# Load order, per-tile LayerNorm and the split of the first two weight chunks at the start of a decoder layer

## The chip, the cores and the metric

The program runs on the 8 cores of one Trainium2 chip. Each core computes one 128-token tile of the output of one batch element, and the cores exchange nothing. The metric is the time of the slowest core, in microseconds (us).

## The reference, cut to what matters

One pre-LayerNorm decoder layer on x of shape (2, 512, 1024), in f32:

```
x = x + attn(layernorm(x))          # 32 heads of 32, rotary positions, softmax, Wo
x = x + matmul(fake_quant(layernorm(x)), fake_quant(ctx))
x = x + ffn(layernorm(x))           # gate, up, down of width 2752, each with a rank-16 term
layernorm(x) = (x - mean) / sqrt(var + 1e-5)
```

The change touches only the start: layernorm(x) for the four token tiles of the core's batch element, and the first products with Wv.

## The kernel before, in words

**Tiles and chunks.** A core needs all four 128x1024 tiles of x of its batch element (tile 0 is its own, in `xres`; tiles 1 to 3 in `xtile`), since keys and values cover all 512 tokens. The weights come in chunks of 128x2048 f32 (1 MB). Chunks 0 and 1 are the two halves (over the 1024 inputs) of the first half of Wv; chunks 2 and 3 are Wq, 4 and 5 the second half of Wv, 6 and 7 Wq again, then keys, Wo and the FFN.

**Three products for one.** Each f32 operand is split in a high part, rounded to fp32r (`w_hi`, `xT_hi`), and a low part, what the rounding left (`base_lo`, `xT_lo`). A projection of chunk c for tile t is 12 matmuls (`product`, L488 to L498): 4 of high by high (part 0), 4 of x low by w high (part 1), 4 of x high by w low (part 2).

**The path of one tile.** VectorE takes the statistics (`load_stats`, L1310), ScalarE the square root (`root`, L871), VectorE finishes rstd with a Newton step (`norm_root`, L1144). Then VectorE normalises even tiles (L1176) and ScalarE odd ones (L881), TensorE turns the tile with 8 transposes into two PSUM banks (`turn_x`, L509), ScalarE copies the high part out (`x_high`, L884) and VectorE computes the low part (`x_low`, L1179). Before the change the scalar steps of tiles 0 and 1, and of 2 and 3, are done as pairs on 128x2 operands.

**The path of a chunk.** A DMA brings it in, one engine rounds it (chunk 0: VectorE, L1328; others: ScalarE, L858), one engine subtracts (`split_low`). For chunks 0 and 1 that is GpSimd (L1080).

**What sets the order.** All five instruction streams are written out by hand, each engine runs its own stream strictly in order, and semaphores tie them. All loads are issued by SyncE from one queue (L435 on). TensorE first runs 140 matmuls on a tile of ones (`keep_warm`, L648), then turns tiles 0 and 1, and projects tiles 0 and 1 with chunks 0 and 1, then tiles 2 and 3 (L661 to L673); after that come chunks 2 to 7 (L674), and the attention.

Of the kernel before, what the change touches and what calls it, by code (L numbers as in the profile page):

```python
# [18 lines left out]
F32 = mybir.dt.float32  # L19
# [3 lines left out]
ALU = mybir.AluOpType  # L23
# [4 lines left out]
P = 128  # L28
# [6 lines left out]
HALF = 512  # L35
# [58 lines left out]
LOW = ["G" if c < 2 or O0 <= c < NATT else "V" for c in range(NCH)]  # L94
# [31 lines left out]
WARM = (140, 20, 65)  # L126
# [24 lines left out]
UNITS = [(0, 0), (0, 1), (1, 0), (1, 1), (0, 2), (0, 3), (1, 2), (1, 3)]  # L151
# [34 lines left out]
def build_program(nc):  # L186
# [140 lines left out]
    tab_loaded, quant_loaded = sem("tab_loaded"), sem("quant_loaded")  # L327
# [60 lines left out]
    with block:  # L388
        @block.sync
        def _(sp):  # L390
# [44 lines left out]
            for t in range(KC):  # L435
# [41 lines left out]
        def _(pe):  # L477
# [178 lines left out]
            pe.wait_ge(tab_loaded, 16)  # L656
            turn_x(0)
            slot = 0

            turn_x(1)  # L660
            for pair in ((0, 1), (2, 3)):  # L661
                for c in range(2):
                    for t in pair:
                        pe.wait_ge(x_hi_made, 2 * t + PROJ[c][2] + 1)
                        weights_hi(c)
                        project(c, t, (0,))
                        pe.wait_ge(x_lo_made, 2 * t + PROJ[c][2] + 1)
                        project(c, t, (1,))
                for c in range(2):
                    for t in pair:  # L670
                        project(c, t, (2,))
                    if pair[0] == 0:
                        turn_x(2 + c)  # L673
# [177 lines left out]
        def _(act):  # L851
# [144 lines left out]
            root(3, KC)  # L996
# [23 lines left out]
            root(4, KC + 1)  # L1020
# [53 lines left out]
        def _(pool):  # L1074
            def split_low(c):

                if LOW[c] == "G":
                    pool.wait_ge(*high_count(c))
                    n = width(c)
                    nc.gpsimd.tensor_tensor(low(c)[:, 0:n], raw(c)[:, 0:n], w_hi[:, c % NW, 0:n].bitcast(F32),  # L1080
                                            ALU.subtract).then_inc(low_made["G"], 1)

# [23 lines left out]
            for c in range(2):  # L1106
                split_low(c)
# [8 lines left out]
        def _(dve):  # L1116
# [27 lines left out]
            def norm_root(k, n, m=1, factor=1.0):  # L1144


                at = slice(n, n + m)
                for i in range(n, n + m):
                    last = nc.vector.bn_aggr(mv[:, i, :], stats[:, i, :, :].rearrange("p h c -> p (h c)"))
                last.then_inc(ln_var, 1)  # L1150
                dve.wait_ge(ln_var, k)
# [4 lines left out]
                if m == 1:
                    nc.vector.scalar_tensor_tensor(out=newt[:, at], in0=rstd[:, at], scalar=var[:, at], in1=rstd[:, at],
                                                   op0=ALU.mult, op1=ALU.mult)
                    link(nc.vector.tensor_scalar(dev[:, at], rstd[:, at], -0.5, factor, ALU.mult, ALU.mult))
                else:  # L1160
                    link(nc.vector.tensor_tensor(newt[:, at], rstd[:, at], rstd[:, at], ALU.mult))
                    link(nc.vector.tensor_tensor(newt[:, at], newt[:, at], var[:, at], ALU.mult))
                    link(nc.vector.tensor_scalar(newt[:, at], newt[:, at], -0.5, 1.5, ALU.mult, ALU.add))

            def norm_scale(n, m=1):
                return nc.vector.tensor_tensor(rstd[:, n:n + m], rstd[:, n:n + m], newt[:, n:n + m], ALU.mult)
# [399 lines left out]
```

## Time and profile before

| | us |
|---|---|
| median of 3 runs | 322.23 |
| lowest, highest of them | 312.36, 324.40 |
| the profiled execution | 311.95 |
| its span on the slowest core (core 4) | 310.2 |
| spans of the eight cores | 307.7 to 310.2 |

The profile describes one execution, on its slowest core unless another is named. Times inside it count from the first instruction of that core; 1.75 us of the profiled execution's time lie outside that span. PE is TensorE's matmul stream, PEld its weight loads, DVE VectorE, ACT ScalarE, POOL GpSimd, SP SyncE. A row of the timeline merges instructions of one line that follow one another: start, time from the first start to the last end, engine, line, operation, count, and in brackets how long the engine had been idle and who released it.

### The profile page before, as it was taken

The page shows a single profiled execution, that of the slowest core. Times are in us where ns is not written, and L with a number is a line of the kernel's source. Part 1 is how long each engine was busy: PE and PEld are TensorE (multiplying, and loading weights), DVE is VectorE, ACT ScalarE, POOL GpSimd, SP SyncE. Part 2 cuts the span into 40 slices and gives each one's busy share as a digit, 9 for nine tenths or more (in the row PEclk, how much of TensorE's full clock was granted, in tenths as well). Part 3 has the DMA queues.
Part 4 walks back from the last instruction along what each step waited for, and adds up shares of the span by engine and source line. Part 5 has one row for each costly group of instructions (what it writes and reads, how often), then busy time and mean ns, then how long its engine had stood idle before and what let it go on. Part 6 is the DMA issues. An engine that isn't in the chain of part 4 may idle for free.

```text
span 310.2 us, 4771 instructions; the slowest of 8 cores (307.7 to 310.2 us)
## 1 busy us (share of the span) xinstructions
PE 293.7 (95%) x1825; PEld 235.4 (76%) x1825; DVE 242.4 (78%) x351; ACT 193.0 (62%) x270; POOL 54.3 (18%) x38
## 2 busy tenths in 40 slices
PE   8698999999999999899979998999999999999995
PEld 8686888888866767667748764788798888989972
DVE  2696898677588788878778779899898998987611
ACT  1425966778656547756767665478687877866310
POOL 0091180033111011745643000000000000000000
PEclk9999999999999999999998999999999999999995
DMA  6999079366960030056059879956999999960001
GB/s 145 309 355 340 36 223 315 114 230 174 271 233 0 2 135 3 0 189 186 0 189 296 331 227 303 350 175 202 314 333 277 381 330 299 328 238 0 0 2 68
DMA packets 16662, 61.29 MB, mean 198 GB/s; under 512 B 1440, under 2 KB 6240, under 8 KB 12544
## 3 DMA queue, kind: packets, MB, share of 16 engines
q1 hardware_dynamic: 16640, 60.99, 60.8%
q8 instruction: 15, 0.25, 0.3%
q14 instruction: 7, 0.06, 0.1%
HBM read 60.46 MB, written 0.52 MB: 197 GB/s over the span
## 4 chain that ended last, share of the span: by engine, by line
PE 62%; DVE 24%; DMA 5%; issue 4%; ACT 3%; SPq 1%; POOL 0%; DVEq 0%; ACTq 0%
PE bank L496 30%; PE bank L827 12%; PE bank L535 6%; DMA xtile<-x 5%; DVE neg_max L1246 3%; PE bank L616 3%; DVE pT_lo L1251 3%; PE bank L565 2%; DVE ext_lo L1129 2%; PE bank L576 2%; DVE base_lo L1137 2%; DVE k_rot L1213 2%; PE bank L593 2%; DVE bank L1215 2%; DVE bank L1220 1%
## 5 line engine op out<-in xcount | busy, mean ns | idle before, releaser
L1129 DVE TENSOR_TENSOR ext_lo<-ext_raw,w_hi 128x2048 fp32r<-128x2048 f32 (+2 forms) x19 | 42.5, 2243 | 5.4 <-ACT w_hi L858 5.2
L858 ACT ACTIVATE w_hi<-base_raw 128x2048 fp32r<-128x2048 f32 (+1 forms) x20 | 38.4, 1923 | 11.4 <-DMA base_raw<-watt 5.3
L1129 DVE TENSOR_TENSOR base_lo<-base_raw,w_hi 128x2048 fp32r<-128x2048 f32 (+1 forms) x18 | 41.1, 2293 | 5.0 <-ACT w_hi L858 4.5
L858 ACT ACTIVATE w_hi<-ext_raw 128x2048 fp32r<-128x2048 f32 (+2 forms) x19 | 35.7, 1878 | 6.7 <-PE bank L778 3.7
L926 ACT ACTIVATE pT_hi<-bank 128x512 f16<-128x512 f32 x32 | 19.2, 599 | 27.8 <-PE bank L576 27.7
L1251 DVE SCALAR_TENSOR_TENSOR pT_lo<-bank,pT_hi 128x512 f16<-128x512 f32 x32 | 22.0, 686 | 9.3 <-ACT pT_hi L926 9.2
L920 ACT ACTIVATE prob<-bank,neg_max 128x512 f32<-128x512 f32 x32 | 21.7, 684 | 5.1 <-DVE neg_max L1246 4.9
L1246 DVE TENSOR_REDUCE neg_max<-bank 128x1 f32<-128x512 f32 x32 | 20.5, 683 | 5.0 <-PE bank L565 5.0
L496 PE MATMUL bank<-w_hi,x3T_hi 128*128 128x512 f32 (+1 forms) x88 | 24.0, 394 | 0.3 <-ACT x3T_hi L1024 0.3
L496 PE MATMUL bank<-w_hi,x3T_lo 128*128 128x512 f32 (+1 forms) x88 | 23.4, 388 | 0.0
L496 PE MATMUL bank<-w_hi,xT_hi 128*128 128x512 f32 x80 | 22.0, 396 | 1.2 <-DVE w_hi L1328 1.2
L1089 POOL TENSOR_TENSOR base_lo<-base_raw,w_hi 128x512 fp32r<-128x512 f32 x16 | 20.5, 1322 | 10.1 <-ACT w_hi L867 10.1
L496 PE MATMUL bank<-w_hi,xT_lo 128*128 128x512 f32 x80 | 21.8, 394 | 0.0
L576 PEld LDWEIGHTS bank<-tab_sb,prob 128*128 128x128 f32 x128 | 15.0, 143 | 7.9 <-issue 5.8
L1102 POOL TENSOR_TENSOR vp<-rope,vp 128x512 bf16<-128x512 f32 x8 | 14.1, 1769 | 36.4 <-DVE vp L1237 36.4
L576 PE MATMUL bank<-tab_sb,prob 128*128 128x128 f32 x128 | 20.5, 284 | 0.0
L496 PE MATMUL bank<-base_lo,xT_hi 128*128 128x512 f32 x80 | 20.4, 393 | 0.0
L593 PE MATMUL bank<-vp,pT_hi 128*128 128x96 bf16 x128 | 14.8, 209 | 4.9 <-DVE pT_lo L1251 4.9
L496 PEld LDWEIGHTS bank<-w_hi,x3T_lo 128*128 128x128 f32 x88 | 16.5, 188 | 3.5
L1097 POOL TENSOR_TENSOR k_rot<-k_rot,rope_k_sb 128x512 f32<-128x512 f32 x8 | 10.3, 1284 | 49.8 <-DVE k_rot L1213 49.8
L496 PEld LDWEIGHTS bank<-w_hi,xT_hi 128*128 128x128 f32 x80 | 14.8, 188 | 4.6 <-ACT xT_hi L887 1.4
L496 PEld LDWEIGHTS bank<-w_hi,x3T_hi 128*128 128x128 f32 x88 | 15.9, 189 | 3.2 <-issue 0.5
(190 smaller groups left out, 640.5 us busy)
## 6 DMA issues: line engine op xcount, KB each, us to landing
base_raw<-watt SPq DMA_DIRECT2D x12, 1024.0 KB, 9.6
ext_raw<-wgu SPq DMA_DIRECT2D x12, 1024.0 KB, 11.3
base_raw<-wgu SPq DMA_DIRECT2D x8, 1024.0 KB, 11.2
ext_raw<-wdown SPq DMA_DIRECT2D x7, 1040.0 KB, 12.6
base_raw<-wdown SPq DMA_DIRECT2D x4, 1040.0 KB, 13.0
c_raw<-ctx SPq DMA_DIRECT2D x8, 512.0 KB, 6.8
base_raw<-watt SPq DMA_DIRECT2D x8, 512.0 KB, 7.4
gb_raw<-gu_b SPq DMA_DIRECT2D x5, 384.0 KB, 8.6
```

The costliest lines, as they stand in the source:

```text
L496: last = pe.matmul(dst, s(k), w[:, k, :], start=(start and part == 0 and k == 0), stop=(stop and part == 2 and k == KCH - 1))
L535: last = pe.matmul(bank[g % 2][:, :], w[:, k, P * (g % 2):P * (g % 2 + 1)], x[:, k, :], start=(j == 0), stop=(j == len(steps) - 1))
L576: last = pe.transpose(bank[p_bank(i)][:, c * P:(c + 1) * P], prob[:, i % NPROB, c * P:(c + 1) * P], ident)
L593: last = pe.matmul(dst[:, 0:n], part[:, i % NPT, c * P:(c + 1) * P], vp[i // HH][:, c, i % HH, 0:n], start=(c == 0 and n == 3 * HD), stop= ...
L827: last = pe.matmul(bank[D_BANK[j]][:, 0:cols], h[0:rows, b % 2, m, :], w[0:rows, at:at + cols], start=(b == 0 and m == 0 and n == 0), stop ...
L858: nc.scalar.activation(w_hi[:, c % NW, 0:width(c)], raw(c)[:, 0:width(c)], ACT.Copy).then_inc(w_hi_made, 1)
L920: nc.scalar.activation(prob[:, i % NPROB, :], bank[S_BANK[i % 2]][:, :], ACT.Exp, bias=neg_max[:, i:i + 1], accum_out=sums[:, i:i + 1]).th ...
L926: nc.scalar.activation(pT_hi[:, i % NPT, :], bank[p_bank(i)][:, :], ACT.Copy, scale=P_SCALE).then_inc(p_hi_made, 1)
L1089: last = nc.gpsimd.tensor_tensor(low(c)[:, cols], raw(c)[:, cols], w_hi[:, c % NW, cols].bitcast(F32), ALU.subtract)
L1129: nc.vector.tensor_tensor(low(c)[:, 0:n], raw(c)[:, 0:n], w_hi[:, c % NW, 0:n].bitcast(F32), ALU.subtract).then_inc(low_made["V"], 1)
L1246: nc.vector.tensor_reduce(neg_max[:, i:i + 1], bank[S_BANK[i % 2]][:, :], AX.X, ALU.max, negate=True).then_inc(max_made, 1)
L1251: nc.vector.scalar_tensor_tensor(out=pT_lo[:, i % NPT, :], in0=bank[p_bank(i)][:, :], scalar=P_SCALE, in1=pT_hi[:, i % NPT, :], op0=ALU.mu ...
```

## The change

- **Loads.** Tile 0, the 128x128 identity alone, chunk 0 in two halves, tile 1, chunk 1 in two halves, tiles 2 and 3, and only then the rest of the table. The first half of a chunk has a semaphore of its own (`half_loaded`).
- **LayerNorm.** Each tile gets its own chain of scalar steps (`norm_root` for one column).
- **High parts.** ScalarE rounds the first half of chunk 0 and both halves of chunk 1, VectorE the second half of chunk 0.
- **Low parts.** VectorE subtracts chunks 0 and 1 in quarters, the first quarter between two steps of a tile's norm chain. GpSimd has no part in it any more.
- **TensorE.** 90 matmuls on ones in place of 140; then tile 0 turned and projected with both chunks, 15 more on ones, tile 1 turned and projected, and so on tile by tile. The product with a chunk's second half waits on its own.

```diff
-LOW = ["G" if c < 2 or O0 <= c < NATT else "V" for c in range(NCH)]
+LOW = ["G" if O0 <= c < NATT else "V" for c in range(NCH)]
-WARM = (140, 20, 65)
+WARM = (90, 20, 65, 15)
-UNITS = [(0, 0), (0, 1), (1, 0), (1, 1), (0, 2), (0, 3), (1, 2), (1, 3)]
+UNITS = [(0, 0), (0, 1), (1, 0), (1, 1), (0, 2), (1, 2), (0, 3), (1, 3)]
...
-                if t == 1:
-                    sp.dma_start(tab[:, :], tab_in).then_inc(tab_loaded, 16)
-                    load_chunk(0)
-                    load_chunk(1)
+            load_x(0)
+            sp.dma_start(ident, tab_in[:, 0:P]).then_inc(ident_loaded, 16)
+            load_halves(0)
+            load_x(1)
+            load_halves(1)
+            load_x(2)
+            load_x(3)
+            sp.dma_start(tab[:, P:], tab_in[:, P:]).then_inc(tab_loaded, 16)
             load_chunk(2)
...
+                        if c < 2 and part == 0 and k == KCH // 2:
+                            weights_hi(c)
...
+            def project_high(c, t):
+
+                pe.wait_ge(x_hi_made, 2 * t + PROJ[c][2] + 1)
+                pe.wait_ge(half_made, c + 1)
+                project(c, t, (0,))
+                pe.wait_ge(x_lo_made, 2 * t + PROJ[c][2] + 1)
+                project(c, t, (1,))
...
+            project_high(0, 0)
+            project_high(1, 0)
+            keep_warm(WARM[3], 3)
             turn_x(1)
+            project_high(0, 1)
+            project_high(1, 1)
+            project(0, 0, (2,))
+            project(0, 1, (2,))
+            turn_x(2)
+            project_high(0, 2)
+            project_high(1, 2)
+            project(1, 0, (2,))
+            project(1, 1, (2,))
+            turn_x(3)
+            project(0, 2, (2,))
+            project(1, 2, (2,))
+            project_high(0, 3)
+            project_high(1, 3)
+            project(0, 3, (2,))
+            project(1, 3, (2,))
...
-            for c in range(2):
-                split_low(c)
...
             load_stats(0)
+            tile_scales(0)
+            cols = slice(KCH * HALF // 2, KCH * HALF)
+            dve.wait_ge(raw_loaded[raw_slot(0)], 16)
+            nc.vector.tensor_copy(w_hi[:, 0, cols], raw(0)[:, cols]).then_inc(first_hi_made, 1)
+            x_low(0)
             load_stats(1)
+            tile_scales(1, lambda: split_low_quarter(0, 0))
+            for j in range(1, 4):
+                split_low_quarter(0, j)
...
```

On ScalarE the order now is this; `dev` is the square root of a tile, `xtile_99` is tile 1, `xtile_101` tile 3, `base_raw_72` chunk 0 and `base_raw_74` chunk 1. Before:

```order
3 L874 ACTIVATE dev<-mv,eps 128x2 [waits ln_var]
4 L881 ACTIVATE xtile_99<-xtile_99,shift,rstd 128x512 [waits ln_rstd]
5 L881 ACTIVATE xtile_99<-xtile_99,shift,rstd 128x512
6 L887 ACTIVATE xT_hi<-bank 128x4x128 [waits x_turned] x4
7 L858 ACTIVATE w_hi<-base_raw_74 128x2048 [waits raw_loaded_b1]
8 L874 ACTIVATE dev<-mv,eps 128x2 [waits ln_var]
9 L881 ACTIVATE xtile_101<-xtile_101,shift,rstd 128x512 [waits ln_rstd]
```

Now, the same stretch of ScalarE's stream:

```order
3 L903 ACTIVATE dev<-mv,eps 128x1 [waits ln_var]
4 L969 ACTIVATE w_hi<-base_raw_72 128x1024 [waits half_loaded0]
5 L916 ACTIVATE xT_hi<-bank 128x4x128 [waits x_turned] x2
6 L969 ACTIVATE w_hi<-base_raw_74 128x1024 [waits half_loaded1]
7 L969 ACTIVATE w_hi<-base_raw_74 128x1024 [waits raw_loaded_b1]
8 L903 ACTIVATE dev<-mv,eps 128x1 [waits ln_var]
9 L910 ACTIVATE xtile_99<-xtile_99,shift,rstd 128x512 [waits ln_rstd]
10 L910 ACTIVATE xtile_99<-xtile_99,shift,rstd 128x512
11 L916 ACTIVATE xT_hi<-bank 128x4x128 [waits x_turned] x2
```

The square root and the normalisation of tile 1, which stood ahead of chunk 1's rounding, stand behind both of its halves.

On TensorE the stretch behind the warm-up; `xtile_98` is tile 0. Before:

```order
7 L514 MATMUL bank<-tab_sb,xtile_99 128x128 [waits ln_x_by_scalar]
8 L514 MATMUL bank<-tab_sb,xtile_99 128x128 x3
9 L514 MATMUL bank<-tab_sb,xtile_99 128x128 [waits ln_x_by_scalar]
10 L514 MATMUL bank<-tab_sb,xtile_99 128x128 x3
11 L496 MATMUL bank<-w_hi,xT_hi 128x512 [waits first_hi_made,x_hi_made]
12 L496 MATMUL bank<-w_hi,xT_hi 128x512 x3
13 L496 MATMUL bank<-w_hi,xT_lo 128x512 [waits x_lo_made]
```

Now, from the first product on:

```order
11 L511 MATMUL bank<-w_hi,xT_lo 128x512 [waits x_lo_made]
12 L511 MATMUL bank<-w_hi,xT_lo 128x512 x3
13 L511 MATMUL bank<-w_hi,xT_hi 128x512 [waits half_made,x_hi_made]
14 L511 MATMUL bank<-w_hi,xT_hi 128x512
15 L511 MATMUL bank<-w_hi,xT_hi 128x512 [waits w_hi_made]
16 L511 MATMUL bank<-w_hi,xT_hi 128x512
17 L511 MATMUL bank<-w_hi,xT_lo 128x512 [waits x_lo_made]
18 L511 MATMUL bank<-w_hi,xT_lo 128x512 x3
19 L666 MATMUL bank<-ones 128x128 x15
20 L529 MATMUL bank<-tab_sb,xtile_99 128x128 [waits ln_x_by_scalar]
```

Tile 0's products with both chunks (the rows from 13 on are chunk 1) now stand ahead of the turning of tile 1.

## Rows read from the trace of the kernel before

**Rows 1.** The page, core 4: share of TensorE's and GpSimd's time, TensorE in 40 slices.
```profile
PE 293.7 (95%) x1825; PEld 235.4 (76%) x1825; DVE 242.4 (78%) x351; ACT 193.0 (62%) x270; POOL 54.3 (18%) x38
...
PE   8698999999999999899979998999999999999995
```

**Rows 2.** Cores: span and mean granted clock.
```profile
core 4: 310.2 us, clock 0.980
core 5: 308.9 us, clock 0.980
```

**Rows 3.** Chain that ended last, core 4: start, us, what.
```profile
21.39 2.91 issue
...
29.99 27.71 PE bank L496 x120
```

**Rows 4.** Timeline of TensorE, core 4, first 41 us.
```profile
12.10 1.94 PE L514 MATMUL bank<-tab_sb,xtile 128*128 128x128 f32 x16 [1.43 <-DVE xtile L1176]
15.23 1.16 PE L496 MATMUL bank<-w_hi,xT_hi 128*128 128x512 f32 x4 [1.19 <-DVE w_hi L1328]
...
26.14 1.12 PE L514 MATMUL bank<-tab_sb,xtile 128*128 128x128 f32 x8 [1.50 <-DVE xtile L1176]
...
37.23 3.83 PE L496 MATMUL bank<-base_lo,xT_hi 128*128 128x512 f32 x16
40.90 1.10 PE L496 MATMUL bank<-w_hi,xT_hi 128*128 128x512 f32 x4
```

**Rows 5.** Timeline of the other engines, core 4.
```profile
6.29 0.69 DVE L1142 BATCH_NORM_STATS2 stats<-xres 128x6 f32<-128x512 f32 x1 [1.57 <-DMA xres<-x]
...
12.96 2.03 ACT L887 ACTIVATE xT_hi<-bank 128x512 fp32r<-128x512 f32 x4
...
15.16 9.19 POOL L1080 TENSOR_TENSOR base_lo<-base_raw,w_hi 128x2048 fp32r<-128x2048 f32 x2 [14.72 <-DVE w_hi L1328]
...
16.56 1.93 ACT L858 ACTIVATE w_hi<-base_raw 128x2048 fp32r<-128x2048 f32 x1 [1.57 <-DMA base_raw<-watt]
...
21.04 0.30 ACT L874 ACTIVATE dev<-mv,eps 128x2 f32<-128x2 f32 x1 [2.55 <-DVE mv L1149]
21.04 3.35 DVE L1152 TENSOR_SCALAR shift<-mv 128x2 f32<-128x2 f32 x1
...
25.67 1.52 ACT L881 ACTIVATE xtile<-xtile,shift,rstd 128x512 f32<-128x512 f32 x2 [4.33 <-DVE shift L1320]
...
41.59 1.91 ACT L858 ACTIVATE w_hi<-base_raw 128x2048 fp32r<-128x2048 f32 x1
```

**Rows 6.** Timeline, core 4: a norm chain of one column, later in the kernel.
```profile
198.23 0.16 DVE L1155 RECIPROCAL rstd<-dev 128x1 f32<-128x1 f32 x1 [0.18 <-ACT dev L874]
...
199.12 1.00 DVE L1176 TENSOR_SCALAR xn<-xres,mv,rstd 128x512 f32<-128x512 f32 x2
```

**Rows 7.** Stretches of core 4: busy times, granted clock, DMA share, GB/s.
```profile
15.00:25.00 10.00, 9.41 (x40) 7.44 (x40) 9.20 (x16) 2.22 (x2) 9.19 (x2) 1.00 1.01 336
```

**Rows 8.** Groups by shape, core 4: the two ScalarE splits.
```profile
L858 ACT ACTIVATE w_hi<-base_raw 128x2048 fp32r<-128x2048 f32 x16 | 30.6, 1917 | 8.5 <-DMA base_raw<-watt 5.3 <-PE bank L778 2.2 <-PE bank L496 0.8
L867 ACT ACTIVATE w_hi<-base_raw 128x512 fp32r<-128x512 f32 x28 | 17.2, 634 | 0.0
```

**Rows 9.** Timeline, core 3: when chunk 0 was there.
```profile
12.21 1.23 DVE L1328 CAST w_hi<-base_raw 128x2048 fp32r<-128x2048 f32 x1 [0.27 <-DMA base_raw<-watt]
```

**Rows 10.** Timeline, core 5: its first matmuls with chunk 2.
```profile
39.40 1.10 PE L496 MATMUL bank<-w_hi,xT_hi 128*128 128x512 f32 x4
```

**Rows 11.** Timeline, core 4: four transposes at either clock.
```profile
162.30 1.11 PE L576 MATMUL bank<-tab_sb,prob 128*128 128x128 f32 x4
165.04 0.60 PE L576 MATMUL bank<-tab_sb,prob 128*128 128x128 f32 x4
```

**Rows 12.** Stretches, core 4: where the clock fell (columns as in rows 7).
```profile
158.00:161.40 3.40, 1.68 (x16) 1.05 (x16) 2.88 (x6) 3.39 (x9) 0.87 (x2) 1.00 0.95 296
161.40:165.00 3.60, 3.60 (x21) 2.64 (x18) 2.74 (x6) 2.22 (x6) 3.60 (x4) 0.53 1.01 309
```

More of the change, by code:

```diff
@@ L326, in build_program @@
     x_loaded = [[sem(f"x_loaded{t}_{h}") for h in range(2)] for t in range(KC)]
-    tab_loaded, quant_loaded = sem("tab_loaded"), sem("quant_loaded")
+    ident_loaded, tab_loaded, quant_loaded = sem("ident_loaded"), sem("tab_loaded"), sem("quant_loaded")
+    half_loaded, half_made = [sem(f"half_loaded{c}") for c in range(2)], sem("half_made")
     c_loaded = [sem(f"c_loaded{i}") for i in range(NCR)]
@@ L433, in load_gu_b, with load_halves, load_x @@
                 sp.dma_start(gb_raw[b % 2][:, :, 0:n], gu_b[:, :, b * HALF:b * HALF + n]).then_inc(gb_loaded[b % 2], 16)
-            for t in range(KC):
+            def load_halves(c):
+                half = KCH * HALF // 2
+                for i, loaded in enumerate((half_loaded[c], raw_loaded[raw_slot(c)])):
+                    sp.dma_start(raw(c)[:, half * i:half * (i + 1)],
+                                 watt[c][:, 2 * i:2 * (i + 1), :].rearrange("p k c -> p (k c)")).then_inc(loaded, 16)
+            def load_x(t):
                 for h in range(2):
@@ L935, in _, with split_half @@
             nc.scalar.activation(warm[:, 0:1], warm[:, 1:2], ACT.Sqrt)
-            root(1, 0, 2)
+            def split_half(c, i):
+                act.wait_ge(raw_loaded[raw_slot(c)] if i else half_loaded[c], 16)
+                cols = slice(KCH * HALF // 2 * i, KCH * HALF // 2 * (i + 1))
+                nc.scalar.activation(w_hi[:, c, cols], raw(c)[:, cols], ACT.Copy).then_inc(w_hi_made if i else half_made, 1)
+            root(1, 0)
+            split_half(0, 0)
+            x_high(0)
+            split_half(1, 0)
+            split_half(1, 1)
+            root(2, 1)
             normalise(1)
-            x_high(0)
             x_high(1)
-            split_high(1)
-            root(2, 2, 2)
+            act.wait_ge(ident_loaded, 16)
+            nc.scalar.activation(ident_b[:, :], ident, ACT.Copy)
+            root(3, 2)
+            x_high(2)
+            root(4, 3)
             normalise(3)
-            act.wait_ge(tab_loaded, 16)
-            nc.scalar.activation(ident_b[:, :], ident, ACT.Copy)
-            x_high(2)
             x_high(3)
@@ L993, in _ @@
                     nc.scalar.activation(warm[:, 0:1], warm[:, 1:2], ACT.Sqrt)
-            root(3, KC)
+            root(KC + 1, KC)
             for h in range(2):
@@ L1142, in norm_stats, with norm_root @@
                 return nc.vector.bn_stats(stats[:, n, h, :], src[:, h * HALF:(h + 1) * HALF])
[L1144 to L1151, printed above, removed]
+            def norm_root(n, factor=1.0, meanwhile=None):
+                at = slice(n, n + 1)
+                nc.vector.bn_aggr(mv[:, n, :], stats[:, n, :, :].rearrange("p h c -> p (h c)")).then_inc(ln_var, 1)
+                dve.wait_ge(ln_var, n + 1)
                 nc.vector.tensor_scalar(shift[:, at], mv[:, at, 0], -1.0, None, ALU.mult)
                 link(nc.vector.tensor_scalar(var[:, at], mv[:, at, 1], EPS, None, ALU.add))
-                dve.wait_ge(ln_dev, k)
+                if meanwhile:
+                    meanwhile()
+                dve.wait_ge(ln_dev, n + 1)
                 link(nc.vector.reciprocal(rstd[:, at], dev[:, at]))
[L1156 to L1166, printed above, removed]
+                nc.vector.scalar_tensor_tensor(out=newt[:, at], in0=rstd[:, at], scalar=var[:, at], in1=rstd[:, at],
+                                               op0=ALU.mult, op1=ALU.mult)
+                link(nc.vector.tensor_scalar(dev[:, at], rstd[:, at], -0.5, factor, ALU.mult, ALU.mult))
             def norm_step(n, dst):
```

57 lines of the change are left out of this document (20 added, 37 removed).

## The prediction

> **What bounds the kernel now.** I read the page first: TensorE's matmul stream is busy 95% of the span, and of the 40 slices only the second (6), one in the attention (7) and the last (5) fall below 8 tenths [rows 1]. So a gain at the start must be an earlier start of a dense TensorE stream. The chain of waits says what holds it: a piece called issue of 2.91 us from 21.39, and from 29.99 on nothing but TensorE for 27.71 us [rows 3]. The timeline gives TensorE's own holes on core 4 [rows 4]: first transposes at 12.10, first product at 15.23 (it waited for chunk 0's high part), a hole of 1.50 us ahead of 26.14, and, as the chain says, none between 29.99 and the 40.90 at which chunk 2 begins. All that the change touches lies ahead of that last moment, which I call the hand-over. If it moves by x us and nothing behind it catches up, the end moves by x.
>
> The hole ahead of 26.14 has a plain cause [rows 5]: a two-column VectorE instruction that began at 21.04 took 3.35 us and ended when GpSimd's two splits (15.16 to 24.35) did. The change takes GpSimd out of this stretch, and this stall with it.
>
> **Loads.** Before, chunk 1 is there at 16.5 on core 4, when ScalarE begins it [rows 5]. By then the queue has carried tiles 0 and 1 (1.05 MB), the table (0.23) and two chunks (2.10), 3.37 MB. In the change chunk 1's second half is preceded by the same, except that only the identity (0.07 MB) of the table goes ahead: 3.21 MB. The 0.16 MB saved are 0.5 us at 336 GB/s [rows 7], so that half lands at about L = 16.0. Bounds: core 3 had chunk 0, 2.33 MB into the queue, by 12.2 [rows 9]; the other 0.88 MB at 336 GB/s would end at 14.8. Core 4 rounded chunk 0 only after its own landing, just ahead of GpSimd's 15.16 [rows 5], with 1.23 us of rounding in between, so about 1.7 us later than core 3; the same scatter upward gives 17.7. I take 16.0, since what decides is bytes, and the bytes ahead of this half hardly change. By 1.7 us per half chunk or tile pair, the first half of chunk 1 is there at 14.3, tile 1 at 12.6, chunk 0 at 9 and 11.
>
> **Tile 0.** Its statistics end at 6.98 [rows 5]. A one-column chain takes 0.89 us from the reciprocal to the normalisation [rows 6] and about 0.65 ahead of it (aggregate, root): normalisation at 8.55, transposes at 9.1 instead of 12.10, three us gained. First product at about 10.7 instead of 15.23. But this head start has only 8 matmuls with chunk 0 to run (3.7 us with chunk 1's), at 0.23 us each (16 in 3.67 us, 37.23 to 40.90 [rows 4]). Then TensorE waits for chunk 1: first half rounded at 15.4, second at 17.1. It ends tile 0 at about 18.5, runs 15 matmuls on ones, 1.0 us, and stands before tile 1 at 19.5. The 15 cost nothing, since tile 1 is later still.
>
> **Tile 1, the step that decides.** ScalarE's stream now holds tile 1's square root behind both halves of chunk 1 (the order shown above), although tile 1 itself has been there since 12.6. So from L on: rounding 128x1024, 1.06 us, interpolated between 0.63 for 512 columns and 1.92 for 2048 [rows 8]; the root 0.30 [rows 5]; reciprocal to the end of the scalar steps 0.89 [rows 6] plus one more small step, 0.20; ScalarE's first normalised half 0.81 (two take 1.52 [rows 5]); four transposes until ScalarE may copy, 0.86 (12.10 to 12.96 [rows 4, 5]); that copy 0.6 (four in 2.03 [rows 5]); semaphore steps between them, 0.3 in all. The sum is 5.0 us: TensorE starts tile 1's products at 21.0. Before, at 21.0, core 4 had run 5.8 us of products and both transposes; now it has run 3.7 us of products and both transposes. The head start is spent, and 2.1 us more are missing.
>
> **From there to the hand-over.** Left are 80 matmuls (48 of high parts for tiles 1 to 3, 32 of low parts), 80 x 0.23 = 18.4 us. Two tiles to turn at 1.12 with the last one's tail [rows 4], about 1.04 without it: 2.1. Waits: tile 2's high copy is needed at once after its transposes, 0.86 + 0.6 - 1.04 = 0.4; its low part comes behind four quarters of VectorE work, about 0.2; tile 3's second half about 0.1. Together 21.2, hand-over at 42.3 instead of 40.90: 1.4 us later on core 4. The 1.50 us hole that goes is already in this: without it the loss would be 2.9. VectorE's added work, eight quarters and two more norm chains, fits: chunk 0's low part is ready near 20.4 and first needed at 24.7, chunk 1's near 28.4 and needed at 31.9. If that cover were gone, each late quarter would cost about 0.7.
>
> **Behind the hand-over.** ScalarE now ends tile 3's copy near 36.1, 6.2 us ahead of the hand-over; before it ended at about 30.7, 10.2 ahead. It has the same list up to chunk 4's rounding, which before began at 41.59 [rows 5] with 1.5 us of waits for TensorE on the way. Its slack shrinks to about nothing, so I add 0.1 us, and 1.0 as the bound.
>
> **Which core.** The hand-over now hangs on L, which is nearly one time for all cores. Cores 4 and 5 have 310.2 - 40.90 = 269.3 and 308.9 - 39.40 = 269.5 us behind it [rows 2, 10]. With L some 0.2 later on one of them, the slowest ends at 42.5 + 269.5 + 0.1 = 312.1, against 310.2: 1.9 us later. The profiled execution took 311.95, 1.75 more than its span, so the same execution would take 313.9, a ratio of 1.006. The median shown is 322.23; the same ratio gives 324.2. The three runs shown lie 12 us apart, so which of them a median falls on moves it more than the change does.
>
> **The clock.** Between the end of 90 warm-up matmuls (before, 140 in under 10 us; now near 7.3) and 21.0, TensorE is busy only in pieces. Later in this kernel, a piece where it was busy 1.68 of 3.40 us was followed by a stretch granted 0.53 of the 2.4 GHz, mostly the 1.2 GHz level [rows 12], and four transposes took 1.11 instead of 0.60 us [rows 11]. The Trainium skill (TensorE: Matmul & The Clock Gate, HAM oscillation) says that waits for transfers between short bursts let the gate close again and that the next burst then starts at half clock; by it this change, which makes the start a row of such bursts, would lose. The trace agrees in that one place; from 15 to 25 us the granted clock was 1.00 right behind holes of 1.43 and 1.19 us [rows 4, 7].
>
> **The rivals.**
> - *Loads come early.* L = 14.8, as core 3's chunk 0 suggests. Hand-over 41.1, end 311 at most: between 0.5 us faster and 0.8 slower, 312.5 for the execution, 322.8 on the median. Against it: before, that same core got chunk 1 no earlier than the others. Chance 0.2.
> - *The head start pays.* Were tile 1's root not held by chunk 1, for instance if ScalarE's halves are shorter or tile 1's chain mostly overlaps them, TensorE would run from 10.7 nearly dense: 96 x 0.23 = 22.1 plus three turned tiles 3.1 make 35.9, 5 us less than 40.90. Half of that is the most I allow while chunk 1 lands near 16: 309.5 for the execution, 319.7 on the median. The order on ScalarE speaks against it. Chance 0.08. Even all 5 us are 1.6%.
> - *The clock falls* between 7.3 and 21 and stays down until the stream is dense. The 6 matmuls of tile 0 behind L then take 2.6 instead of 1.4 us, the 15 on ones 2.0 instead of 1.0, the transposes 0.5 more, so tile 1 starts 2.7 later, and a further dense stretch of 3.6 us at about 0.53 costs 1.7 more. Together 4.4 on top of 1.9: 318.3 for the execution, 328.8 on the median, just over 2%. It decides only if the low clock outlasts the start of tile 1; if it ends earlier it costs under 2 us. Chance of the whole 0.05.
> - *It is absorbed*: some later wait swallows the delay and the ratio is 1.000 to 1.003, 322.7. For it: on the chain behind 81 us ScalarE and VectorE take turns with TensorE. Against: those waits hang on TensorE's own products. Chance 0.1.
>
> **How the numbers follow.** My forecast has 0.57. A run of this kernel can be told from no change by about 2%, 6 us. Faster by that needs more than the whole stream can give: 0.02. Slower by it needs the clock, or L beyond 20: 0.04. The rest, 0.94, is within 2%. On the median the terms' own range is 319.7 to 328 (L at 17.7 adds 1.7 to 324.2, ScalarE's bound 0.9, a short low clock the rest); because the lowest run shown is 312.36 and a median may fall there, the range goes down to 311.
>
> **What would show it.** Right: transposes of tile 0 near 9.1, a TensorE hole of about 2 us before chunk 1's first product, tile 1's root on ScalarE directly behind the second half's rounding, tile 1's products near 21.0, no 3 us VectorE instruction, hand-over near 42.3. Wrong: tile 1's root ahead of 16, the hand-over before 40, a granted clock under 1.00 in the first 30 us, or a hole in TensorE between 42 and 58.

## The result and the profile after

The changed kernel took 1.0124 of the time of before, 95% interval 1.0087 to 1.0161: slower, by more than the forecast's 1.006. Medians: 327.11 us (8 runs, 315.55 to 330.01) against 322.58 (8 runs, 312.0 to 325.04). The profiled execution took 316.38 us, 4.4 more than that of before. Some executions of either kernel show one die, or both, at a lower granted clock and run some per cent longer; the ratios leave these out, and e6, e7, e8 and e11 had no others (the kernel before beside them took 328.37 us), so they have no interval and are read ahead of 24 us alone.

The page of after (core 2, the slowest). In the 40 slices of TensorE the third, 15.7 to 23.6 us, is now 6 and was 9 [rows 1]; in the line of the granted clock the second and third are 8 and 7. From the fourth on, both lines read much as before:

```profile
PE 295.5 (94%) x1788; PEld 236.0 (75%) x1790; DVE 245.7 (78%) x369; ACT 194.3 (62%) x274; POOL 45.1 (14%) x36
...
PE   8669999999998999989979998999999999999995
...
PEclk9879999999999999999997999999999999999995
```

The cores, which answer to [rows 2]; core 2 ends last:

```profile
core 2: 314.3 us, clock 0.971
...
core 4: 311.7 us, clock 0.976
core 5: 312.5 us, clock 0.965
```

TensorE's timeline of core 4, which answers to [rows 4]:

```profile
8.74 1.04 PE L529 MATMUL bank<-tab_sb,xtile 128*128 128x128 f32 x8
12.09 1.20 PE L511 MATMUL bank<-w_hi,xT_hi 128*128 128x512 f32 x4 [2.31 <-ACT xT_hi L916]
13.12 1.73 PE L511 MATMUL bank<-w_hi,xT_lo 128*128 128x512 f32 x4
16.93 2.35 PE L511 MATMUL bank<-w_hi,xT_hi 128*128 128x512 f32 x4 [2.08 <-ACT w_hi L969]
19.08 1.64 PE L511 MATMUL bank<-w_hi,xT_lo 128*128 128x512 f32 x4
20.56 1.01 PE L666 MATMUL bank<-ones 128*128 128x128 bf16 x15
21.41 1.04 PE L529 MATMUL bank<-tab_sb,xtile 128*128 128x128 f32 x8
22.70 1.20 PE L511 MATMUL bank<-w_hi,xT_hi 128*128 128x512 f32 x4 [0.25 <-ACT xT_hi L916]
...
43.56 1.10 PE L511 MATMUL bank<-w_hi,xT_hi 128*128 128x512 f32 x4
```

The reader is to see four things. Tile 0 is turned at 8.74 and its first product starts at 12.09 instead of 15.23. There are two holes, 2.31 us ahead of that first product and 2.08 us ahead of the first product with chunk 1. The same four x-low products take 1.73 and 1.64 us here and 1.08 later. And tile 1's products start at 22.70, so the hand-over is at 43.56 instead of 40.90.

ScalarE and VectorE on that core, which answer to [rows 5] and [rows 6]: the landings of chunk 0's first half (10.50) and chunk 1's second (16.95), tile 1's root behind it, and the norm chain that waits for this root. The 3.35 us instruction of VectorE is gone.

```profile
10.50 1.06 ACT L969 ACTIVATE w_hi<-base_raw 128x1024 fp32r<-128x1024 f32 x1 [4.42 <-DMA base_raw<-watt]
...
16.95 1.06 ACT L969 ACTIVATE w_hi<-base_raw 128x1024 fp32r<-128x1024 f32 x1 [0.17 <-DMA base_raw<-watt]
17.92 0.28 ACT L903 ACTIVATE dev<-mv,eps 128x1 f32<-128x1 f32 x1
...
18.23 0.17 DVE L1185 RECIPROCAL rstd<-dev 128x1 f32<-128x1 f32 x1 [2.20 <-ACT dev L903]
19.13 1.52 ACT L910 ACTIVATE xtile<-xtile,shift,rstd 128x512 f32<-128x512 f32 x2 [0.94 <-DVE shift L1343]
```

Stretches of core 4 (columns as in [rows 7]). The last three numbers are granted clock, DMA share, GB/s. Before, the clock was 1.00 in every stretch up to 60 us on every core, and 6 to 9 us had 288 GB/s on this core.

```profile
6.00:9.00 3.00, 3.00 (x49) 3.00 (x48) 1.61 (x6) 0.08 (x1) 0.00 (x0) 1.00 0.83 186
...
12.00:16.00 4.00, 2.76 (x8) 1.59 (x8) 3.90 (x9) 0.80 (x3) 0.00 (x0) 0.68 1.01 313
16.00:20.00 4.00, 3.07 (x7) 2.05 (x8) 1.70 (x8) 2.89 (x5) 0.00 (x0) 0.50 1.06 372
20.00:24.00 4.00, 3.75 (x32) 3.00 (x31) 2.23 (x5) 1.94 (x4) 0.00 (x0) 0.97 1.02 319
```

The chain on core 2, which answers to [rows 3]: a load holds it until 17.9, and then TensorE itself.

```profile
6.10 11.80 DMA base_raw<-watt
...
19.03 2.42 PE bank L511 x6
21.46 1.62 PE bank L666 x15
...
24.26 5.77 PE bank L511 x24
```

Below, four moments are given as means over the eight cores of a profile: L (ScalarE begins to round the second half of chunk 1, or the whole of it in kernels that round it in one piece), the start of tile 1's first product, the hand-over (chunk 2's first matmul), and the span behind it.

| kernel | L | tile 1's products | hand-over | rest | ratio, 95% |
|---|---|---|---|---|---|
| before | 16.54 | | 40.14 | 268.5 | |
| after | 17.14 | 23.28 | 44.13 | 268.7 | 1.0124 (1.0087 to 1.0161) |
| e1: clock kept up | 17.49 | 22.26 | 43.10 | 269.5 | 1.0109 (1.0084 to 1.0135) |
| e12: clock kept up, tile 1's root first, no 15 on ones | 17.14 | 21.03 | 41.88 | 268.9 | 1.0105 (1.004 to 1.017) |
| e13: whole chunks, the change's order of loads, ScalarE and TensorE reordered | | 19.0 | 41.64 | 268.8 | 1.0047 (1.0012 to 1.0082) |
| e14: tile 1 loaded ahead of chunk 0, new VectorE order too | 15.9 | | 39.55 | 268.7 | 0.9984 (0.9956 to 1.0013) |

The rest is the same within 1 us, so the change's loss of 4.0 us lies ahead of the hand-over. On the slowest core it is 314.3 - 310.2 = 4.1 us.

### The profile page after: what moved, and what is told of

The parts are those of the page before. It is cut to its first block, busy times and chain, and to the rows that moved or that the text cites. A ratio compares the mean times of both kernels' runs of the same rounds, so it can differ in the third digit from the quotient of the medians.

```text
span 314.3 us, 4725 instructions; the slowest of 8 cores (311.6 to 314.3 us)
## 1 busy us (share of the span) xinstructions
PE 295.5 (94%) x1788; PEld 236.0 (75%) x1790; DVE 245.7 (78%) x369; ACT 194.3 (62%) x274; POOL 45.1 (14%) x36
## 4 chain that ended last, share of the span: by engine, by line
PE 53%; DVE 22%; DMA 12%; ACT 7%; issue 3%; SPq 2%; DVEq 0%; ACTq 0%
PE bank L511 22%; PE bank L856 12%; DMA base_raw<-watt 8%; DMA c_raw<-ctx 4%; PE bank L550 4%; DVE neg_max L1268 3%; PE bank L631 3%; DVE pT_lo L1273 3%; PE bank L580 2%; DVE ext_lo L1158 2%; PE bank L591 2%; DVE base_lo L1168 2%; PE bank L608 2%; ACT q L944 2%; DVE k_rot L1235 2%
## 5 line engine op out<-in xcount | busy, mean ns | idle before, releaser
L1158 DVE TENSOR_TENSOR ext_lo<-ext_raw,w_hi 128x2048 fp32r<-128x2048 f32 (+2 forms) x19 | 42.5, 2242 | 5.4 <-ACT w_hi L887 5.2
L887 ACT ACTIVATE w_hi<-base_raw 128x2048 fp32r<-128x2048 f32 (+1 forms) x19 | 36.4, 1922 | 11.4 <-DMA base_raw<-watt 5.5
L511 PE MATMUL bank<-w_hi,xT_hi 128*128 128x512 f32 x80 | 23.1, 409 | 5.9 <-ACT xT_hi L916 3.4
L511 PE MATMUL bank<-w_hi,xT_lo 128*128 128x512 f32 x80 | 23.4, 417 | 0.0
L511 PEld LDWEIGHTS bank<-w_hi,xT_hi 128*128 128x128 f32 x80 | 14.8, 191 | 10.7 <-ACT xT_hi L916 4.2
L511 PEld LDWEIGHTS bank<-w_hi,xT_lo 128*128 128x128 f32 x80 | 16.0, 200 | 3.8
L511 PEld LDWEIGHTS bank<-w_hi,x3T_hi 128*128 128x128 f32 x88 | 15.9, 189 | 3.2 <-issue 0.5
## 6 DMA issues: line engine op xcount, KB each, us to landing
base_raw<-watt SPq DMA_DIRECT2D x10, 1024.0 KB, 10.7
```

Source lines behind the costliest of these rows:

```text
L887: nc.scalar.activation(w_hi[:, c % NW, 0:width(c)], raw(c)[:, 0:width(c)], ACT.Copy).then_inc(w_hi_made, 1)
L1158: nc.vector.tensor_tensor(low(c)[:, 0:n], raw(c)[:, 0:n], w_hi[:, c % NW, 0:n].bitcast(F32), ALU.subtract).then_inc(low_made["V"], 1)
```

## The experiments

### Keeping the clock up: e1

```diff
-WARM = (90, 20, 65, 15)
+WARM = (110, 20, 65, 15)
+            keep_warm(24, 3)
             project_high(0, 0)
+            keep_warm(45, 3)
             project_high(1, 0)
```

> Edit: the changed kernel with more matmuls on ones: 110 instead of 90 at the start, 24 between tile 0's transposes and its first product, 45 ahead of chunk 1's first product. Nothing else. In the changed kernel's trace the granted clock was 0.5 between 12 and 20 us on core 4, and tile 1's products began 5.8 us after chunk 1's second half had landed (16.9 to 22.7), where my sum had 5.0. Theory 'clock': with the holes filled the granted clock stays at 1.00 in the first 25 us, the six matmuls behind the landing, the 15 on ones and the hand-over to chunk 2 come 0.8 to 1.5 us earlier, and the ratio to the kernel before falls from 1.012 to 1.008 or 1.009. Theory 'loads alone': the landing and the ScalarE order behind it set everything, the clock costs nothing, and the ratio stays at 1.012.

Measured: granted clock 1.00 on seven cores (core 4: 0.77 and 0.81 between 12 and 20 us), hand-over 43.10, 1.03 earlier than after; chunk 1 landed 0.35 later. From L to tile 1's products it is 4.77 us instead of 6.14. TensorE on core 6:

```profile
18.42 0.73 PE L511 MATMUL bank<-w_hi,xT_hi 128*128 128x512 f32 x2 [0.46 <-ACT w_hi L971]
18.99 1.09 PE L511 MATMUL bank<-w_hi,xT_lo 128*128 128x512 f32 x4
19.92 1.01 PE L666 MATMUL bank<-ones 128*128 128x128 bf16 x15
20.77 1.04 PE L529 MATMUL bank<-tab_sb,xtile 128*128 128x128 f32 x8
22.06 1.20 PE L511 MATMUL bank<-w_hi,xT_hi 128*128 128x512 f32 x4 [0.25 <-ACT xT_hi L918]
```

The clock was worth 1.4 us from L on (6.14 - 4.77). It is not the whole loss, and the ratio shows little of it: 1.0109, where the theory had 1.008 to 1.009, lies inside the interval of after. TensorE has no hole here but for half a us: its own row behind L, the 15 on ones in it, now leads to tile 1.

### Tile 1's root ahead of chunk 1's rounding: e2, e6

```diff
             x_high(0)
+            root(2, 1)
             split_half(1, 0)
             split_half(1, 1)
-            root(2, 1)
             normalise(1)
```

> Edit: on ScalarE tile 1's square root stands ahead of chunk 1's first half instead of behind its second half; tile 1's normalisation stays where it was. Theory 'order': VectorE then has the scalar steps done long before chunk 1 lands, tile 1's normalisation follows the second half's rounding directly, and its products begin about 1.4 us earlier (0.28 root, 0.9 VectorE steps, 0.2 small step and semaphore); hand-over 1.4 us earlier, ratio about 1.008. Theory 'TensorE is late anyway' (clock low, the products of tile 0 and the 15 on ones take until 21.4): the transposes can start only when these are done, and the gain is 0.3 us or less, ratio 1.011 to 1.012.

e2 gave 1.0159 (1.0129 to 1.019), hand-over 44.13, as after; the clock was low again (0.50 to 0.66 on every core in at least one of the stretches from 12 to 16 and 16 to 20 us). e6 is e1's edit and this one together:

> The changed kernel with the extra throw-away matmuls that kept the clock up (e1) and with tile 1's root ahead of the second half of chunk 1 on ScalarE (e2). Theory A (the order on ScalarE gates tile 1 once the clock is up): normalising begins about 1.0 us earlier, tile 1's products about 0.8 us earlier than in e1 (hand-over mean 42.3 against 43.10), ratio near 1.008. Theory B (TensorE is late in any case, since it still owes tile 0's part of chunk 1): hand-over within 0.3 of 43.1, ratio 1.011.

On the seven cores with a clock of 1.00 tile 1's products start 4.75 us behind L, as in e1. On core 6 of e6 the normalising starts 1.25 us earlier than in e1 (19.49 there), and nothing follows from it, since ScalarE's copy then waits 1.63 us for TensorE:

```profile
15.44 0.30 ACT L905 ACTIVATE dev<-mv,eps 128x1 f32<-128x1 f32 x1 [2.78 <-DVE mv L1180]
...
18.24 1.51 ACT L912 ACTIVATE xtile<-xtile,shift,rstd 128x512 f32<-128x512 f32 x2
21.37 1.08 ACT L918 ACTIVATE xT_hi<-bank 128x512 fp32r<-128x512 f32 x2 [1.63 <-PE bank L529]
```

So ScalarE's order, which the prediction called the step that decides, does not decide: theory B. It is a near thing: on core 6 of e1 the first half of tile 1 was normalised at about 20.3 (an estimate, 19.49 and the 0.81 for half of it), 0.5 us before TensorE came to its transposes at 20.77.

### The 15 matmuls on ones: e12

```diff
-            keep_warm(WARM[3], 3)
             turn_x(1)
```

(from e6)

> e6 (clock kept up, tile 1's root first) without the 15 matmuls on ones between tile 0's part of chunk 1 and tile 1's transposes. Theory A (with the clock up, TensorE's own row behind chunk 1's second half is what tile 1 waits for, and the 15 stand in it): tile 1's products start 0.8 us earlier, at the landing of the half plus 3.9 instead of 4.75 us, hand-over about 42.3 where the clock is 1.00. Theory B (tile 1's chain over ScalarE and VectorE is as late): the start moves by under 0.3 us.

Measured: tile 1's products at L + 3.89 (e6: 4.75 at full clock), hand-over 41.88. Theory A: 0.86 us, with the root moved first. With the root behind chunk 1, where the change has it, ScalarE would be next in 0.5 us, so there the 15 are worth about 0.5 (an estimate from the 0.5 us above). Core 6:

```profile
19.66 1.03 PE L529 MATMUL bank<-tab_sb,xtile 128*128 128x128 f32 x8
20.94 1.20 PE L511 MATMUL bank<-w_hi,xT_hi 128*128 128x512 f32 x4 [0.25 <-ACT xT_hi L917]
```

### Halves and wholes: e11, e8

e11 is the kernel before with chunks 0 and 1 loaded as two halves each, in the old order:

```diff
-                    load_chunk(0)
-                    load_chunk(1)
+                    load_halves(0)
+                    load_halves(1)
...
```

> The kernel before with one thing of the change: chunks 0 and 1 loaded as two halves each (4 KB rows), in the old order of loads, all else as it was. Theory A (packet size): chunk 1's rounding on ScalarE starts about 1.0 us later than the 16.25 to 16.84 of the kernel before, hand-over mean 40.1 + 0.5 to 1.0, ratio 1.002 to 1.003. Theory B (order or start-up): chunk 1 within 0.3 us of before, ratio 1.000.

ScalarE began chunk 1 at 17.75 (mean) instead of 16.54, 1.2 us later; the rate from 6 to 9 us was 221 to 251 GB/s instead of 288 to 314, and from 9 to 12 us 220 to 270 instead of 309 to 328. A stretch of core 6 of e11, and the rounding in its timeline; before, this core had 297 GB/s in that stretch at a DMA share of 0.92, and rounded at 16.45:

```profile
6.00:9.00 3.00, 3.00 (x58) 3.00 (x56) 1.57 (x3) 0.00 (x0) 0.00 (x0) 1.00 0.93 251
```

```profile
17.63 1.91 ACT L868 ACTIVATE w_hi<-base_raw 128x2048 fp32r<-128x2048 f32 x1 [2.79 <-DMA base_raw<-watt]
```

Theory A: halves slow the queue, in the old order of loads too. The hand-over of cores 6 and 7 (clock 1.00 until 60 us) was 40.78 and 41.40 against 40.06 and 39.66. The median was 328.75 against 328.37, 1.0012 without an interval.

e8 is e1 with whole chunks:

```diff
-            load_halves(0)
+            load_chunk(0)
...
-            load_halves(1)
+            load_chunk(1)
...
```

> e1 with chunks 0 and 1 each loaded by one issue in rows of 8 KB instead of two in rows of 4 KB; ScalarE's two roundings of each stay. Theory A (4 KB packets take as long as 8 KB ones, so the halves slow the queue between 6 and 9 us): the rate in 6 to 9 us is 290 GB/s or more instead of 150 to 230, chunk 1's second half is rounded from about 16.6 instead of 17.5 (mean of the cores), hand-over mean 42.2, 0.9 under e1, ratio 1.008. Theory B (the slow stretch is all cores reading the same chunk at once, or start-up in itself): the rate stays under 240 GB/s, the rounding within 0.3 of 17.5, hand-over 43.1 or, since chunk 0's first half now waits for the whole, the same.

The rate in 6 to 9 us rose to 256 to 283 GB/s (A wanted 290; the chip is that of e11), and chunk 1 was there at 16.50, 1.0 us earlier than its second half in e1. But tile 1's products started at 22.23, in e1 at 22.26. Both roundings now wait for the whole, 2.00 us in a row, and end when the second half's did. Core 6:

```profile
16.41 2.00 ACT L971 ACTIVATE w_hi<-base_raw 128x1024 fp32r<-128x1024 f32 x2 [3.24 <-DMA base_raw<-watt]
```

Halves cost a us in the queue and give it back in the rounding. I was right on the cause and wrong on what mending it is worth. That the length of the rows (4 KB instead of 8) and not the number of issues slows the queue was not told apart.

### GpSimd's stall by itself: e5

The kernel before, with chunks 0 and 1 subtracted by VectorE, chunk 0 behind x's low parts and chunk 1 behind the norm chain of tiles 2 and 3.

```diff
-LOW = ["G" if c < 2 or O0 <= c < NATT else "V" for c in range(NCH)]
+LOW = ["G" if O0 <= c < NATT else "V" for c in range(NCH)]
...
```

> Edit: the kernel before with one part of the change: chunks 0 and 1 are subtracted on VectorE (whole, 2.3 us each), chunk 0 behind tile 1's low part and chunk 1 behind tile 2's normalisation; GpSimd has no work there. Theory 'the GpSimd stall was on the path': the 3.35 us VectorE instruction at 21.04 takes 0.2, and against it stand 2.3 us of subtraction ahead of tile 2's statistics, so tile 2's transposes come 0.5 to 1.3 us earlier and the ratio is 0.996 to 0.999. Rival: VectorE is now the late one (statistics wait behind the subtraction) and the ratio is 1.000 to 1.004.

Ratio 0.9999 (0.9978 to 1.0021), hand-over 40.49. The stalled instruction is gone, but its hole has only moved: on core 4, TensorE now waits 1.10 us for the subtraction itself.

```profile
26.26 2.13 PE L496 MATMUL bank<-base_lo,xT_hi 128*128 128x512 f32 x8 [1.10 <-DVE base_lo L1129]
```

On the eight cores this hole is 1.10 to 1.55 us; the one it replaces was 0.61 to 1.50. So the 1.50 us hole of [rows 4] was not there to be had by handing GpSimd's work to VectorE in this place; another place on VectorE was not tried.

### Chunk 0 for both tiles first: e3, e7, e13

e3 multiplies tiles 0 and 1 by chunk 0 ahead of anything of chunk 1, and rounds chunk 1 later:

```diff
             project_high(0, 0)
-            project_high(1, 0)
-            keep_warm(WARM[3], 3)
             turn_x(1)
             project_high(0, 1)
-            project_high(1, 1)
             project(0, 0, (2,))
             project(0, 1, (2,))
+            project_high(1, 0)
+            project_high(1, 1)
...
```

> Edit: tile 1 is normalised (ScalarE) and turned (TensorE) while chunk 1 is still on its way, and TensorE runs chunk 0's products with tiles 0 and 1, low parts too, ahead of all of chunk 1's; the 15 matmuls on ones are gone. Loads as in the changed kernel. Theory 'the head start has too little work': TensorE gets 3.7 us of products (chunk 0 with tile 1, chunk 0's low parts) that do not need chunk 1; hand-over 2 to 4 us earlier than in the changed kernel, near that of before (40.9 on core 4) or up to 1 us ahead; ratio 0.998 to 1.005. Theory 'loads bound it': the hand-over stays within 1 us of the changed kernel's (43.6 on core 4), ratio 1.010 or more.

1.0183 (1.0143 to 1.0222), hand-over 43.94. TensorE's stream starts earlier, but at the low clock. Two stretches of core 4, and in its timeline four products that take 1.20 at full clock:

```profile
16.00:20.00 4.00, 1.97 (x8) 1.57 (x8) 2.76 (x9) 2.92 (x5) 0.00 (x0) 0.50 1.07 391
20.00:24.00 4.00, 3.92 (x10) 3.11 (x11) 3.80 (x10) 1.99 (x5) 0.00 (x0) 0.58 1.00 338
```

```profile
20.08 2.08 PE L511 MATMUL bank<-w_hi,xT_hi 128*128 128x512 f32 x4 [0.17 <-ACT xT_hi L915]
```

Its hand-over is no later than after's, its ratio is 0.6% higher; that part is not explained. e7 adds throw-away matmuls:

```diff
-WARM = (90, 20, 65, 15)
+WARM = (110, 20, 65, 15)
+            keep_warm(24, 3)
             project_high(0, 0)
+            keep_warm(45, 3)
             turn_x(1)
```

> The changed kernel with tile 1 normalised, turned and multiplied by chunk 0 ahead of anything of chunk 1 (e3), and with the throw-away matmuls. e3 alone started its dense stream at 19.2 to 20.3 us, but at half clock. Theory A (clock and order together hide the gain): granted clock 1.00 throughout, dense stream from about 18.5, hand-over mean 41.5 to 42.0 (2 us ahead of the 43.9 of e3), ratio 1.004 to 1.006. Theory B (landing times gate it): tile 1's low parts or chunk 1 are late next, hand-over near 43, ratio 1.010.

On the five cores that kept a clock of 1.00 tile 1's products started at 19.9 to 20.7, not at 18.5; on three it fell to 0.57 to 0.62 between 20 and 24 us. All eight had two holes before it, of 0.81 to 0.92 and of 0.77 us. ScalarE had chunk 1's first half between tile 1's normalising and its copy. e13 mends this too, with whole chunks and 60 on ones in place of 45:

```diff
-            split_half(1, 0)
             x_high(1)
+            split_half(1, 0)
```

> The change's order of loads by tiles (tile 0, chunk 0, tile 1, chunk 1), with all that the other runs named mended: clock kept up by throw-away matmuls, chunks 0 and 1 whole in 8 KB rows, tile 1 multiplied by chunk 0 ahead of chunk 1, its copies ahead of chunk 1's rounding, no 15 matmuls on ones. Theory A (the order of loads itself is what loses: tile 1 comes behind chunk 0, and TensorE has 1.9 us of products until then): dense stream from about 19.5, hand-over 42.0, still 1.5 to 2 us later than before, ratio 1.004. Theory B (the loss was in the details): hand-over 40.1 or less, ratio 1.000 or less.

1.0047 (1.0012 to 1.0082), hand-over 41.64, clock 1.00 everywhere up to 60 us, and TensorE on core 6 without a hole:

```profile
14.45 3.52 PE L666 MATMUL bank<-ones 128*128 128x128 bf16 x60
17.84 1.36 PE L529 MATMUL bank<-tab_sb,xtile 128*128 128x128 f32 x8
19.18 1.21 PE L511 MATMUL bank<-w_hi,xT_hi 128*128 128x512 f32 x4
```

The numbers are those of theory A: the hand-over is still 1.5 us later than before, and the 60 on ones are 3.5 us in which there is nothing to multiply. That the order of loads itself costs this is not shown, because VectorE's order was left as in the change: tile 1's statistics stand behind tile 0's low part, and a quarter of chunk 0 stands inside tile 1's norm chain. VectorE on core 6, and below it the row of core 3, the only core where the second half of tile 1 came later than VectorE did:

```profile
12.46 1.29 DVE L1206 TENSOR_TENSOR xT_lo<-bank,xT_hi 128x512 fp32r<-128x512 f32 x2 [0.88 <-ACT xT_hi L917]
13.66 1.28 DVE L1174 BATCH_NORM_STATS2 stats<-xtile 128x6 f32<-128x512 f32 x2
...
15.47 0.69 DVE L1169 TENSOR_TENSOR base_lo<-base_raw,w_hi 128x512 fp32r<-128x512 f32 x1
```

```profile
15.07 0.69 DVE L1174 BATCH_NORM_STATS2 stats<-xtile 128x6 f32<-128x512 f32 x1 [1.19 <-DMA xtile<-x]
```

On the other seven cores tile 1 had landed at 11.6 to 13.0 us (issue plus the time to landing), and its statistics began 0.7 to 1.6 us later, 1.1 in the mean. The quarter costs some 0.5 more: from tile 1's root to its normalising it is 1.75 us on core 6 here (15.22 to 16.97) and 1.22 in e1 (18.27 to 19.49), which has no quarter there. So up to 1.6 us of the late start of tile 1, an estimate, may be VectorE's order and not that of the loads. No run moves VectorE's order alone.

### Both tiles ready when chunk 0 lands: e14, e15

```diff
             load_x(0)
             sp.dma_start(ident, tab_in[:, 0:P]).then_inc(ident_loaded, 16)
+            load_x(1)
             load_chunk(0)
-            load_x(1)
             load_chunk(1)
...
             turn_x(0)
             keep_warm(24, 3)
+            turn_x(1)
+            keep_warm(24, 3)
             project_high(0, 0)
-            keep_warm(60, 3)
-            turn_x(1)
             project_high(0, 1)
...
```

The engines' orders change with it: ScalarE normalises tile 1 ahead of chunk 0's rounding, and VectorE takes tile 1's statistics and its whole norm chain ahead of tile 0's low part, with no quarter in between.

> e13 with tile 1 loaded ahead of chunk 0 and both tiles normalised and turned before it lands; when chunk 0 is there, 32 products follow at once. Theory A (what pays is that both tiles stand ready when chunk 0 lands, near 12): first product at about 13, nearly dense from there, 96 products and two turned tiles behind it, hand-over 38.0 to 39.0, 1.1 to 2.1 us ahead of the 40.14 of before, granted clock 1.00, ratio 0.993 to 0.997. Theory B (chunk 0's low part, now wholly on VectorE, or chunk 1's rounding is late next): a hole of 1 us or more between 16 and 20, hand-over 40, ratio 1.000.

Hand-over 39.55, 2.1 us ahead of e13 and 0.6 ahead of before, for the loads' order and VectorE's together; ratio 0.9984 (0.9956 to 1.0013). No hole as theory B had it, but the products began at 15.05 (mean), not at 13. Core 2:

```profile
12.84 1.36 PE L529 MATMUL bank<-tab_sb,xtile 128*128 128x128 f32 x8 [1.25 <-ACT xtile L911]
...
15.35 1.17 PE L511 MATMUL bank<-w_hi,xT_hi 128*128 128x512 f32 x4
```

e15 puts chunk 0's rounding ahead of tile 1's normalising, and tile 0's products ahead of tile 1's transposes:

```diff
             x_high(0)
-            normalise(1)
             split_half(0, 0)
+            normalise(1)
...
-            keep_warm(24, 3)
-            turn_x(1)
-            keep_warm(24, 3)
+            keep_warm(45, 3)
             project_high(0, 0)
+            turn_x(1)
             project_high(0, 1)
...
-            x_low(1)
             for j in range(4):
                 split_low_quarter(0, j)
+            x_low(1)
```

> e14 with chunk 0's rounding ahead of tile 1's normalising on ScalarE, its low quarters ahead of tile 1's low part on VectorE, and tile 0's products with chunk 0 ahead of tile 1's transposes; 45 throw-away matmuls bridge the wait for chunk 0. In e14 the products began at 14.7 to 15.4, behind tile 1's transposes and a chunk 0 rounding that ScalarE had queued behind tile 1. Theory A (that queueing is what holds e14): first product near 13.1, tile 1's transposes near 15.0, dense from there, granted clock 1.00, hand-over mean 38.6 to 38.9, ratio 0.993 to 0.997. Theory B (chunk 1's landing near 16 and rounding near 18, or chunk 0's low part, is late next): a hole between 17 and 20 and a hand-over within 0.3 of e14's 39.55, ratio 0.998.

First product at 13.50, 1.55 us earlier; hand-over 39.47, 0.08 earlier. 1.0026 (0.9989 to 1.0062). Core 2:

```profile
14.21 1.17 PE L511 MATMUL bank<-w_hi,xT_hi 128*128 128x512 f32 x4 [1.67 <-ACT w_hi L969]
...
16.15 1.03 PE L529 MATMUL bank<-tab_sb,xtile 128*128 128x128 f32 x8
17.43 1.20 PE L511 MATMUL bank<-w_hi,xT_hi 128*128 128x512 f32 x4 [0.25 <-ACT xT_hi L916]
```

Neither theory. The transposes of tile 1 and the 0.25 us behind them, which e14 had inside the wait for chunk 0, now stand inside the stream: 25.97 us from first product to hand-over instead of 24.50. On core 2 chunk 0's rounding began at 13.01, released by its load; that landing is what bounds the start. No version was faster than before by more than its interval. In the profiled execution e15's hand-over is 0.7 us earlier than before's and the rest 0.6 longer (269.1); why is open.

## Why the prediction held in direction and missed in size

Forecast: 1.9 us on the span, ratio 1.006. Measured: 4.1 us, 1.0124. The outline of the mechanism (head start spent waiting for chunk 1; tile 1 at L plus a fixed sum; nothing behind the hand-over gives it back) is what the trace shows; two terms in it were too small (the landing and the clock), and what tile 1 waited for was TensorE and not ScalarE. By its steps:

- **Loads: a term that missed.** "What decides is bytes" gave L = 16.0; it was 16.24 to 17.92, mean 17.14, so 1.1 us too early, though inside the bound of 17.7 on all but two cores. The rate was not that of before: 149 to 231 GB/s between 6 and 9 us instead of 288 to 314, made up for in part from 9 to 12 us (313 to 387 instead of 309 to 328). By 16 us a core's queue had carried 3.50 MB in the mean, before 3.70 (rates times stretches), which at the 361 to 396 GB/s from 16 us on is some 0.5 us. The rest of the 1.1 is that 3.95 MB had passed when this half was there, 0.74 more than stood ahead of it; before it was 3.87, 0.50 more. Why more of the later loads went with it is open. e11 shows the slower rate for the halves alone. Whole chunks would not have brought tile 1 forward (e8).
- **Tile 0.** Transposes at 8.74 for 9.1. First product 12.09 for 10.7, since chunk 0's half came at 10.50 and not at 9.
- **Tile 1: a sum right for the wrong reason.** L + 5.0 was forecast by way of ScalarE's root. With the clock up it is 4.75, but e6 shows that the root does not lead there; the path is TensorE's own work behind L. ScalarE's chain, summed to 5.0, would have led to about 4.3 (an estimate from core 6 of e1: 17.31 to 20.3, and the 1.29 us there from the first transpose to the first product). The 15 matmuls that "cost nothing" cost 0.86 with the root out of the way (e12).
- **The clock: the rival with a chance of 0.05 happened in its short form,** which had no chance and no term of its own, though a granted clock under 1.00 in the first 30 us stood among the signs of being wrong. Every core was granted 0.50 to 0.73 in at least one of the stretches from 12 to 16 and 16 to 20 us; by 24 us all were up. It cost 1.4 us (6.14 - 4.77), within the "under 2 us" named for a dip that ends at the start of tile 1. The four products at 19.08, the first of them in a stretch granted 0.50, took 1.64 us, where four of the same take 1.08 at 23.74. The Trainium skill (TensorE: Matmul & The Clock Gate, HAM oscillation) says that a short burst behind a wait for a transfer starts at half clock; here the trace agrees, with the 0.50 from 16 to 20 us. I had the rule and [rows 12], and let the 1.00 of [rows 7] weigh more; but before, TensorE ran 30 matmuls on core 4 from 9 to 12 us and 20 from 12 to 16, and now 8 and 8.
- **From restart to hand-over.** 21.2 forecast, 20.86 measured on core 4. (Added to 21.0, the 21.2 makes 42.2; the prediction has 42.3.) The stall that goes was counted in rightly, as no hole on core 4 from there to the hand-over is above 0.25 us.
- **Behind the hand-over.** 0.1 forecast, 268.7 against 268.5 measured.
- **Which core.** Hand-over 45.09 on core 2, not 42.5: L scattered by 1.7 us over the cores and was 17.92 there, 1.7 later than forecast; tile 1's products came 6.34 us behind it instead of 5.0; from there it was 20.83. Behind the hand-over 269.2 were left, forecast 269.6.

By means of hand-over: e13 to e14, which moves tile 1's load ahead of chunk 0 and tile 1's chain forward on VectorE, is 2.1 us, and how much of it is the loads' order is open; the 15 on ones are up to 0.9; the clock 1.0 to 1.4. They overlap with other edits, so these are sizes and not a sum.

## What to carry to other kernels

A head start on a piece is worth only as much work as its next operand lets it run: here 8 products, 1.9 us, against the 1.6 MB of loads (tile 1, chunk 1) that follow. Load first whatever lets the most matmuls run per byte once the large operand lands, and put the small work (statistics, transposes) inside that wait: e14, which does both, hands over 2.1 us ahead of e13, though no run beat the kernel before. Look at every engine's order before you blame the loads: the statistics of a tile that had landed waited 1.1 us for VectorE here. Where a change thins out TensorE's work at the start, price the low clock as a term and not as a remote rival, and price every matmul on ones that stands behind the last landing.

## What was not expected of the hardware

- Two loads of 0.5 MB in 4 KB rows in place of one of 1 MB in 8 KB rows brought the rate between 6 and 9 us from 288 to 314 down to 221 to 251 GB/s at nearly the same DMA share (0.92 to 1.00 and 0.89 to 1.01), with the order of loads as before (e11). Later in the changed kernel, from 12 to 16 us, when chunk 1's halves were under way, the rate was 287 to 315, not below the 254 to 282 of before.
- The clock was not the same on all cores of one execution: in e7, between 20 and 24 us, it was 0.57 to 0.62 on three cores and 1.00 on five, behind nearly the same holes (0.81 to 0.92 and 0.77 us).
